# Prologue of a fused gated-delta-attention kernel: gate projections within the first q/k stage, first norms by Ln, Exp and a Newton step, context weights loaded in place, exponentials in odd slots

## The diff under test

- Gates: the eight gate projections move from behind the first q/k stage into it (four ahead of the third q/k chunk, four behind the first products). ScalarE copies them out after its first two chunks and does softplus and sigmoid in one piece behind its third; VectorE does the absolute values behind its third chunk and the rest (a sum, a scan over 2048 elements, a scaling) behind its fifth. The decays are masked ahead of the first solve and their exponential stands at the start of the next stage.
- The q/k stage of head 1 and the half of head 2 are one stage of 12 chunks, with weights and taps of head 2 made ready on the way; GpSimd makes the low part of head 2's weights after 13 elimination steps (eight before).
- The first inverse norms: ScalarE takes Ln, then Exp with scale -0.5, GpSimd refines with one Newton step, in place of four `pow` operations. The later heads keep `pow`.
- VectorE's share of the first solve begins at r = 19 in place of 17.
- The gathered context weights are loaded straight into the block-diagonal operand by four transfers, where one transfer and four copies did it.
- The loads of the mixing matrices go v head by v head, and the first `apply_mix` of a period waits for the first head's alone.
- The decay exponential of a later head stands in an odd slot each time.

The diff, without the new names of tiles and semaphores:

```diff
+        norms_set, root_ln, root_set = map(sem, ("norms_set", "root_ln", "root_set"))
...
         BEFORE_CAUSE = -1000.0
-        FIRST_SPLIT = 18
+        FIRST_SPLIT = 20
...
                     if n == MASK:
-                        exps[((s + 2) // NU, (s + 2) % NU)] = kk + 1
+                        u = s + 3 - s % NV
+                        exps[(u // NU, u % NU)] = kk + 1
...
             load_x(0)
-            load_x(1)
...
             sp.wait_ge(st_gath, 16)
-            sp.dma_start(cw, gathered_d.rearrange("(q b) (c d) -> (b c) q d", b=QB, d=T)).then_inc(ld_cw, 16)
-            for g in range(2, NCH):
+            sp.wait_ge(zero_cw, 1)
+            gathered = gathered_d.rearrange("(q b) (c d) -> b c q d", b=QB, d=T)
+            for b in range(QB):
+                sp.dma_start(cw_blk[32 * b:32 * b + 32, :, 32 * b:32 * b + 32], gathered[b]).then_inc(ld_cw, 16)
+            for g in range(1, NCH):
...
                 src = mix_d[kk].rearrange("(q b) v s t -> b v s q t", b=QB)
-                for b in range(QB):
-                    for v in range(NV):
+                for v in range(NV):
+                    for b in range(QB):
                         sp.dma_start(mixT[32 * b:32 * b + 32, v, q0:q1, 32 * b:32 * b + 32],
-                                     src[b, v, :, q0:q1]).then_inc(loaded, 16)
+                                     src[b, v, :, q0:q1]).then_inc(loaded[v], 16)
...
                     sp.wait_ge(o_mm, kk * NU + 1 - NV)
-                load_mix(kk, 0, NQUAD - QC, ld_mix)
+                load_mix(kk, 0, NQUAD - QC, (ld_mix, ld_mix_second))
...
                     sp.wait_ge(o_mm, kk * NU + 1)
-                load_mix(kk, NQUAD - QC, NQUAD, ld_mix_end)
+                load_mix(kk, NQUAD - QC, NQUAD, (ld_mix_end, ld_mix_end))
...
                 sp.wait_ge(wqk_ready, 2 * n)
-                if n > 3:
-                    sp.wait_ge(taps_set, 2 * (n - 3))
+                if n > 1:
+                    sp.wait_ge(taps_set, 2 * (n - 1))
...
+            sp.wait_ge(g_cums, 2)
+            store_gates(cums_d, gtmp, 0, st_cums)
+            sp.wait_ge(st_cums, 32)
+            load_decays(0)
+            sp.wait_ge(betas_act, 1)
+            store_gates(gates_d[NVH:2 * NVH], graw, NVH, st_betas)
...
             load_prods(0)
-            sp.wait_ge(g_cums, 2)
-            store_gates(cums_d, gtmp, 0, st_cums)
-            sp.wait_ge(betas_act, 1)
-            store_gates(gates_d[NVH:2 * NVH], graw, NVH, st_betas)
-            sp.wait_ge(st_cums, 32)
-            load_decays(0)
...
             split(wab_hi, wab_lo, wab_in, wab_split, 1)
-            qk_rest(1)
...
-                return ([norms]
-                        + [lambda n=n: norm_powers(n) for n in range(N_POW)]
+                def first_squares():
+
+                    pool.wait_ge(ld_prods, 16)
+                    alone(pool)
+                    diag = solve[:, 0:T * RW][:, 0:(T - 1) * (RW + 1) + 1:RW + 1]
+                    pool.tensor_scalar(norm_sq[:, 0, :], diag, 1e-24, None, ALU.max).then_inc(norms_set, 1)
+                    pool.tensor_scalar(norm_sq[:, 1, :], prods[:, :, 2 * T], 1e-24, None, ALU.max).then_inc(norms_set, 1)
+
+                def first_norms():
+
+                    sq, tmp, inv = norm_sq[:, :, :], norm_tmp[:, :, :], inv_norm[:, :, :]
+                    pool.wait_ge(root_set, 1)
+                    pool.tensor_tensor(tmp, inv, inv, ALU.mult).then_inc(solve_chain, 1 + N_POW - 3)
+                    done[0] += 1 + N_POW - 3
+                    after()
+                    link(pool.tensor_tensor(tmp, tmp, sq, ALU.mult))
+                    after()
+                    link(pool.tensor_scalar(tmp, tmp, -0.5, 1.5, ALU.mult, ALU.add))
+                    after()
+                    link(pool.tensor_tensor(inv, inv, tmp, ALU.mult))
+
+                return (([norms] + [lambda n=n: norm_powers(n) for n in range(N_POW)] if kk else [first_squares, first_norms])
...
+            pool.wait_ge(g_cums, 1)
+            pool.memset(first_of, 0.0).then_inc(zero_mix, 1)
+            differences(0)
+            pool.wait_ge(st_betas, 32)
+            pool.memset(mix[:, :, TH:T, 0:TH], 0.0)
+            qk_rest(1)
             first_parts = solve_parts(0, 1)
+            first_step = BEFORE_STEPS + 1 - N_POW
             for n, piece in enumerate(first_parts):
-                if n == 1 + N_POW + 2:
+                if n == first_step + 12:
+                    qk_rest(2)
+                if n == first_step + 20:
                     vz_rest(0)
-                    pool.wait_ge(g_cums, 2)
-                    pool.memset(first_of, 0.0).then_inc(zero_mix, 1)
-                    pool.wait_ge(st_cums, 32)
-                    pool.memset(mix[:, :, :, :], 0.0)
-                    pool.wait_ge(st_betas, 32)
-                    differences(0)
-                if n == BEFORE_STEPS + 6:
-                    qk_rest(2)
...
-            pe.wait_ge(zero_cw, 3)
+            pe.wait_ge(ld_cw, 16 * QB)
...
                     qk_proj(w, w % 2, (w - w0) * CH, first)
+                if first:
+                    pe.wait_ge(wab_split, 1)
+                    for g in range(NCH // 2):
+                        gates_of(g)
                 for w in range(w0, w0 + n_ch - 2):
-                    qk_proj(w + 2, w % 2, (w + 2 - w0) * CH, False)
+                    if w + 2 == 2 * NCH:
+                        pe.wait_ge(wqk_ready, 6)
+                    qk_proj(w + 2, w % 2, (w + 2) % NCH * CH, False)
...
-
-            def stage1_end(w0, n_ch, between=()):
+                    if w == 0:
+                        for g in range(NCH // 2, NCH):
+                            gates_of(g)
+
+            def stage1_end(w0, n_ch):
...
                 for w in (w0 + n_ch - 2, w0 + n_ch - 1):
-                    for g in between[w - (w0 + n_ch - 2)] if between else ():
-                        gates_of(g)
...
                     if j == 0:
-                        pe.wait_ge(ld_mix, (i + 1) * (16 * QB * NV))
+                        pe.wait_ge(ld_mix, (i + 1) * (16 * QB))
+                    if j == 1:
+                        pe.wait_ge(ld_mix_second, (i + 1) * (16 * QB))
...
             stage1(0, NCH, True)
-            pe.wait_ge(wab_split, 1)
-            stage1_end(0, NCH, ((0,), (1, 2)))
-            for g in range(3, NCH):
-                gates_of(g)
+            stage1_end(0, NCH)
             pe.wait_ge(wqk_ready, 4)
-            stage1(NCH, NCH, False)
-            stage1_end(NCH, NCH)
-            pe.wait_ge(wqk_ready, 6)
-            stage1(2 * NCH, AHEAD, False)
+            stage1(NCH, AT_ONCE, False)
...
             v_proj(0, 0, 0)
-            stage1_end(2 * NCH, AHEAD)
+            stage1_end(NCH, AT_ONCE)
...
+            def qk_weights_high(n):
+
+                act.wait_ge(ld_wqk, (n + 1) * 16)
+                act.wait_ge(k_mm, n * NCH)
+                act.activation(wqk_hi[:, :, :], wqk_in[:, 0:4 * P].rearrange("p (a b) -> p a b", a=4),
+                               ACT.Copy).then_inc(wqk_high, 2)
+
+            def copy_taps(dst):
+
+                return act.activation(dst[:, :, :], wqk_in[:, 4 * P:4 * P + 8].rearrange("p (a b) -> p a b", a=2), ACT.Copy)
...
+            def first_root():
+
+                act.wait_ge(norms_set, 2)
+                act.activation(inv_norm[:, :, :], norm_sq[:, :, :], ACT.Ln).then_inc(root_ln, 1)
+                act.wait_ge(root_ln, 1)
+                act.activation(inv_norm[:, :, :], inv_norm[:, :, :], ACT.Exp, scale=-0.5).then_inc(root_set, 1)
...
                     act.activation(qk_conv[par][a], qk_banks[par][a][:, :], ACT.Copy,
-                                   scale=taps_qk[:, a, TAPS - 1:TAPS]).then_inc(tap, 1)
+                                   scale=taps_early(w)[:, a, TAPS - 1:TAPS]).then_inc(tap, 1)
...
-            def stage1(w0, n_ch, first, behind={}):
+            def stage1(w0, n_ch, first, behind, begin=()):
...
                 tap_qk(w0 + 1, 1, first)
+                for part in begin:
+                    part()
...
             act.wait_ge(consts_set, 1)
-            stage1(0, NCH, True)
-            qk_high(1)
-            for n in range(GG):
-                gate_out(n)
-            soft_gates()
-            vz_high(0)
-            betas()
-            stage1(NCH, NCH, False, {2: lambda: decay_exp(0)})
-            qk_high(2)
-            stage1(2 * NCH, AHEAD, False, {AHEAD - 2: lambda: tap_v(0, 0)})
+            def gates_out(*n):
+
+                for g in n:
+                    gate_out(g)
+
+            def gates_done():
+
+                soft_gates()
+                betas()
+
+            stage1(0, NCH, True, {0: lambda: gates_out(0, 1), 1: lambda: gates_out(2, 3), 2: gates_done,
+                                  5: lambda: qk_weights_high(1)})
+            copy_taps(taps_qk).then_inc(taps_set, 2)
+            act.wait_ge(taps_set, 2)
+
+            def next_weights():
+
+                qk_weights_high(2)
```

(32 more changed lines are left out.)

## What the kernel has to compute

```python
w = cond_weights[itok]                              # [128, 32, 32]
c = einsum('bct,bcd->bdt', x, w)                    # conditioned tokens, 128 sequences of 32
q, k, v = silu(causal_conv4(c @ W_qkv))             # 16 q/k heads, 32 v heads, width 128
q, k = l2norm(q), l2norm(k)                         # a / max(sqrt(sum(a*a)), 1e-12)
beta = sigmoid(c @ W_b)
g = -exp(A_log) * softplus(c @ W_a + dt_bias)       # log of the decay
for t in range(32):                                 # per sequence and v head
    state = state * exp(g[t])
    delta = (v[t] - k[t] @ state) * beta[t]
    state = state + outer(k[t], delta)
    o[t] = q[t] @ state
y = o * silu(c @ W_z)
y = y * rsqrt(mean(y*y) + 1e-6) * norm_w
x = x + y @ W_out
h = x @ W.T + per-sequence low-rank adapter(x)
x = x + (fwht(silu(h @ W1.T) * (h @ W3.T))) @ W2.T
```

## The kernel as it stood

| | before |
|---|---|
| time, median of 3 runs | 2461.44 us (2456.2 to 2462.65) |
| profiled execution, its own time | 2458.59 us |
| its span in the trace | 2456.8 us |
| mean granted TensorE clock | 0.986 |
| busy PE / DVE / ACT / POOL | 2364.1 / 1908.6 / 1414.0 / 1785.7 us |
| share of the chain that ended last: PE / ACT / DVE / issue | 93% / 2% / 2% / 2% |

### One profiled run, no edit

The page is one execution under the profiler, slowest core; times in us unless marked ns, Lnnn a source line. Parts: engine busy times, 40 slices in busy tenths (PEclk is TensorE's granted clock), DMA queues, the critical chain, the costliest instruction groups (busy, mean ns, idle before and its releaser), DMA issues.

```text
span 2456.8 us, 70811 instructions
## 1 busy us (share of the span) xinstructions
PE 2364.1 (96%) x29120; PEld 2047.3 (83%) x29120; DVE 1908.6 (78%) x3293; ACT 1414.0 (58%) x2644; POOL 1785.7 (73%) x1696
## 2 busy tenths in 40 slices
PE   6758999999999999999999999999999999999999
PEld 5547888888888888888888888888888888788888
DVE  5676898888898989898989888888888888642222
ACT  5745666666666666666666666666665554423232
POOL 2587988898888888888888888797978971432322
PEclk9878999999999999999999999999999999999999
DMA  4212112112121212121212121212121111000000
GB/s 129 58 33 65 52 37 61 30 50 41 50 41 50 40 50 41 50 41 50 41 50 41 50 41 50 41 50 41 46 40 44 32 36 64 1 9 17 9 17 18
DMA packets 238865, 105.02 MB, mean 43 GB/s; under 512 B 218080, under 2 KB 227040, under 8 KB 234080
## 3 DMA queue, kind: packets, MB, share of 16 engines
q1 hardware_dynamic: 170832, 83.13, 12.6%
q10 hardware_dynamic: 67584, 17.05, 3.0%
q0 software_dynamic: 144, 0.52, 0.1%
HBM read 61.08 MB, written 39.58 MB: 41 GB/s over the span
## 4 chain that ended last, share of the span: by engine, by line
PE 93%; ACT 2%; DVE 2%; issue 2%; POOL 1%; DMA 1%; POOLq 0%; ACTq 0%; DVEq 0%
PE psA L725 15%; PE psW L851 15%; PE psB L725 15%; PE psS L725 12%; PE psO L841 10%; PE psT L821 4%; PE psW L927 4%; PE psR L832 3%; PE psR L773 3%; PE psA L927 2%; PE psB L927 2%; PE psR L927 2%; PE psS L927 2%; PE psR L779 1%; DVE conv L1351 1%
## 5 line engine op out<-in xcount | busy, mean ns | idle before, releaser
L1351 DVE SCALAR_TENSOR_TENSOR conv<-psA,taps_v,conv 128x496 f32<-128x496 f32 (+2 forms) x768 | 546.6, 712 | 11.2 <-ACT conv L1123 0.7
L1387 DVE SCALAR_TENSOR_TENSOR acc<-psW,rstd,acc 128x256 f32<-128x256 f32 x1024 | 424.1, 476 | 122.8 <-PE psW L851 74.4
L282 POOL TENSOR_TENSOR solve<-solve,step_tmp 128x62 f32<-128x62 f32 (+17 forms) x496 | 442.4, 892 | 38.9
L1351 DVE SCALAR_TENSOR_TENSOR conv_half<-psS,taps_qk,conv_half 128x496 f32<-128x496 f32 (+2 forms) x648 | 461.0, 711 | 7.7
L280 POOL TENSOR_TENSOR step_tmp<-solve 128x62 f32<-128x62 f32 (+17 forms) x496 | 411.9, 830 | 32.0
L851 PE MATMUL psW<-wo_hi,y_halves 128*128 128x256 f32 x2048 | 398.7, 293 | 3.6 <-DVE acc L1387 3.6
L620 POOL TENSOR_TENSOR rstd<-ms,half 128x8 f32<-128x8 f32 x128 | 209.5, 1636 | 225.8 <-ACT ms L1158 225.8
L851 PEld LDWEIGHTS psW<-wo_hi,y_halves 128*128 128x128 f32 x2048 | 316.0, 191 | 4.4 <-DVE acc L1387 4.1
L841 PE MATMUL psO<-mixbuf,vtok 128*128 128x128 f32 x2048 | 288.4, 284 | 31.7 <-issue 24.5
L841 PEld LDWEIGHTS psO<-mixbuf,vtok 128*128 128x128 f32 x2048 | 257.4, 193 | 51.9 <-issue 25.7
L851 PE MATMUL psW<-wo_lo,y_halves 128*128 128x256 f32 x1024 | 289.2, 282 | 0.0
(11 more groups left out here) (262 smaller groups left out, 5566.2 us busy)
## 6 DMA issues: line engine op xcount, KB each, us to landing
prods_d<-rows ACTq DMA_DIRECT2D x128, 130.0 KB, 2.9
solve<-prods_d SPq DMA_DIRECT2D x16, 1040.0 KB, 4.8
mix_d<-solve SPq DMA_DIRECT2D x16, 1024.0 KB, 3.9
mixbuf<-mix_d SPq DMA_DIRECT2D x128, 112.0 KB, 2.9
wvz_in<-in_w_vz SPq DMA_DIRECT2D x16, 516.0 KB, 4.1
wqk_in<-in_w_qk SPq DMA_DIRECT2D x16, 260.0 KB, 2.7
acc<-in_x SPq DMA_DIRECT2D x8, 512.0 KB, 6.5
wo_in<-in_w_o SPq DMA_DIRECT2D x16, 256.0 KB, 4.4
```

Of the source, the lines that this page charges most:

```text
L282: lambda: eng.tensor_tensor(rows_, rows_, tmp, ALU.subtract))
L1351: return dve.scalar_tensor_tensor(d, s, w[:, TAPS - 1 - j:TAPS - j], d, ALU.mult, ALU.add)
L1387: last = dve.scalar_tensor_tensor(acc[:, quad + q, :], psWv[:, q, :], rstd[:, u // NV % 2, par, q:q + 1], acc[:, quad + q, :], ALU.mult, A ...
```

## A guess before measuring

It took TensorE, nearly never idle from the first apply_mix, as the bound; the first solve ending 8 us later, less 6 us given back, made about +2 us: likeliest 2464 us, range 2452 to 2475 us.

## On the chip

Change in run time: +0.22%.

| | before | after |
|---|---|---|
| time, median of 20 runs each | 2459.34 us (2456.05 to 2462.65) | 2464.18 us (2460.16 to 2470.51) |
| ratio to before | | 1.0022, 95% interval 1.0016 to 1.0029 |
| profiled execution: time; span | 2458.59; 2456.8 us | 2462.54; 2460.7 us |

The changed kernel takes 4.8 us more: a small loss, clear of the measurement's uncertainty. The busy times of the engines hardly move: TensorE's matmuls 2366.1 us (2364.1 before), VectorE 1903.4 (1908.6), ScalarE 1414.1 (1414.0), GpSimd 1767.9 (1785.7).

What follows compares the result with a forecast made beforehand.

Steps and rivals of the forecast that it cites:

- the time moves with the first `apply_mix`: TensorE is nearly never idle from its first apply_mix, at 194.0 us; the first solve ahead ends about 8 us later.
- The first solve's inverse roots near 105: Prologue: with the first stage's products there near 102 us, the root comes near 105 us.
- its first elimination step near 120: GpSimd's first step of the first solve comes near 120 us in place of 127.4.
- head 2's convolutions near 146: Head 2's weights come after 13 steps of 22 us; TensorE and VectorE stand until about 146, where convolutions began at 142.1.
- The gates inside the stage as the main harm: First q/k stage: taking in the gates adds 23 us, with VectorE's work there standing still for ScalarE.
- gates that fit without a standstill: First stage grows +11 in place of +23 us, first apply_mix some 6 us earlier than before, time about 2450 us.
- The `pow` against Ln, Exp and Newton: First inverse norms, ahead of the first elimination step: the pow of 15.0 us gives way to about 4 us.
- The two more steps of VectorE in the first solve: VectorE's share of the first solve starts near 167 in place of 161.7 and has two more steps of 1.6 us each.
- One v head's matrices at a time: First apply_mix of a period: waiting for one v head gives back 2 us at once, nearly 2 us at the next period.
- Odd slots "perhaps 2 us": Decay exponential of later heads in odd slots: gives back perhaps 2 us more.
- my sum: Whole kernel: +8 us for the first solve's later end, less 6 us given back, about +2 us.

## Review

### Why the prediction was right, and where only its sum was

I forecast 2464 us, barely slower than before and most likely within 0.3%; measured were 2464.18 us against 2459.34 before, ratio 1.0022.

The main cause of the loss is the place of head 2's weights in GpSimd's queue: GpSimd makes their low part after 13 elimination steps of the first solve (seven before), TensorE and VectorE stand about 15 us for it, and VectorE's share of the first solve, on which the first `apply_mix` waits, begins at 170.6 us in place of 161.7. With that operation six steps earlier (and the one on the v/z weights four pieces earlier) the kernel took 2456.29 us: 7.9 us less than the changed kernel, and 0.13% less than the kernel before.

- That the time moves with the first `apply_mix`, which waits for the first solve: half right. I had the solve end 8 us later; its last part began 6.3 us later, and the third chunk's output was 7.3 us late. But that `apply_mix` itself came only 3.1 us later: what stands behind it followed the end of the solve and not the start of the matmul.
- The first solve's inverse roots near 105, its first elimination step near 120, head 2's convolutions near 146: in the trace these came at 107.5, 123.2 and 150.5. The products were there at 100.9, about as foreseen (102); the error is on ScalarE, which between 101.5 and 108.8 loads a table for Exp, one for Ln, again one for Exp and one for Silu, 1.3 us each. At its end VectorE stands 5.4 us and TensorE 5.7 us for ScalarE.
- The gates inside the stage as the main harm: half right. The stage is 24.0 us longer, as foreseen (23). But with the gates put back behind the stage, and all else as changed, the kernel took 2465.31 us, no less than with the gates inside, and its first step came at 124.8, within the 123.2 to 126.0 of the four kernels with the gates inside and the same norms. What was gained by an early end of the stage was lost by late decays, behind which the products were loaded. I had named gates that fit without a standstill as the strongest way to a gain. No run tried that, nor gates behind the stage with the products loaded first, as in the kernel before, nor either with head 2's weights early.
- The `pow` against Ln, Exp and Newton: I had 11 us saved. With `pow` put back the first step came 5.1 us later and the kernel took 2467.33 us, 3.2 more in four runs. From the squares to the first scaling it is 8.3 against 12.7 us, so 4.4 saved: ScalarE's stretch, with the decay exponential ahead of it, takes 6.2 us of the 8.3, and `pow` undisturbed takes 11.9 us, not the 15.0 that it took before beside VectorE's gate sums.
- The two more steps of VectorE in the first solve, at 1.6 us each: wrong. All 19 steps took 15.0 us, where 17 had taken 17.4, since GpSimd had ended its own steps at 171.7, 1.1 us after VectorE's began, and VectorE's steps are shorter while GpSimd is idle (0.42 against 0.70 us, below). With head 2's weights early, where GpSimd worked on until 173.3, the 19 took 17.7.
- One v head's matrices at a time, 2 us at once and 2 later: wrong, it is nothing. With both heads waited for the kernel took 2464.28 us, the same as the changed one. The output behind the first `apply_mix` waits on GpSimd's `rstd`, which stands behind head 1's `pow`; the step that failed is that an earlier matmul moves all that follows. The `pow` start when the first solve has ended and both heads' matrices are out, whichever of them the matmul waits for.
- Odd slots "perhaps 2 us": right sign and, as a sum, about the size. With even slots the kernel took 2467.48 us, 3.3 more in five runs. They save 7.4 us in the second and third period (no waits of 2.8 and 1.9 us for ScalarE, behind which eight matmuls took 1.98 us in place of 1.13) and lose some 4 us in the 14th period and at the change to the feed-forward part, for a cause that is open.
- Not in the sum at all: the feed-forward part is 2.5 us longer by the span of the stores of the result, in all seven kernels with the three new tiles, also in the kernel before with those tiles alone. The measured time of that one, 2459.26 us, doesn't show it: in its trace the part ahead is shorter by 4.0 us.

So that 2464 us was met within 0.2 us is luck. The time of the kernel before that I had to add my sum to was 2461.44 us, the median of three runs; over 20 runs it is 2459.34; the change that I forecast was about +2 us, and +4.8 were measured. And in the sum errors cancelled: against my +2 us the solve's end is 1.7 less, the v heads' wait 4 more, the feed-forward part 2.5 more and the odd slots 1.3 less, together +5.5 (+3.0 without the feed-forward part, which no measured time shows). The sign and the mechanism, a solve that ends late by a standstill ahead of head 2, were met, and the run with the early weights bears them out.

### What to carry to other kernels

When one engine's queue holds a small operation that another engine needs, compare its place in the queue with the moment of need, each counted from the event that both follow: here both run from the inverse root, and 22 us of steps stood ahead of it in the queue, and the other engine had stood for 14.5 us when it came. Where two chains take turns at being last, taking work off one (gates, norms) is worth what the other leaves; undo each part by itself before crediting it. And behind an event that comes earlier, look for the next queue with a long operation ahead of a short one.

### What was not expected of the hardware

VectorE's two-operand work in SBUF is slower while GpSimd works. One elimination operation of VectorE with GpSimd at work, and the same with GpSimd idle, from the timelines of the kernel with head 2's weights made six steps earlier and of the changed kernel:

```profile
164.13 0.70 DVE L287 TENSOR_TENSOR step_tmp<-solve 128x255 f32<-128x255 f32 x1
```

```profile
174.33 0.42 DVE L287 TENSOR_TENSOR step_tmp<-solve 128x255 f32<-128x255 f32 x1
```

0.70 against 0.42 us for 255 elements; and four `pow` of GpSimd took 15.0 us beside VectorE's work on the gates, 11.9 us elsewhere. The Trainium skill's page "GPSIMD Engine Reference", section "Key points", says that GpSimd shares its SBUF interfaces with VectorE, with contention for VectorE instructions that have two SBUF inputs; the two rows agree for VectorE. GpSimd is slowed too, by the `pow` above and by one operation of the changed kernel that it began while VectorE wrote `wo_lo` from two SBUF inputs (from 167.76, 0.74 us):

```profile
167.99 0.75 POOL L287 TENSOR_TENSOR step_tmp<-solve 128x112 f32<-128x112 f32 x1
```

The same operation on 112 elements took 0.39 us in the kernel before, there beside VectorE's shorter elimination steps. No run was made for this alone.

Ln followed by Exp on ScalarE cost a table load between them, 1.28 us at 105.97 in the changed kernel. The Trainium skill's page "ScalarE: Activation LUTs", section "Table sets: the hidden batching unit", says that one set holds both and that the pair needs one load; in this trace it took two.

The feed-forward part's 2.5 us with three unused tiles, 392 against 399 ns for the matmul that reads `wvz_lo` and 388 against 394 for the one that reads `xlo`, was in no sum of mine: the stores' span went from 274.1 to 276.6 us in the trace of the kernel before with those tiles alone. In what way they do it is open, and the times of that kernel (ratio 1.0001, 0.9991 to 1.0011) neither show nor exclude it.
